# Heads in pairs, masks on VectorE and normalisation on ScalarE in two attention loops

## The chip, the cores and the metric

The kernel runs on one core of a Trainium2 chip. The metric is device time in microseconds (us) of one launch. Five engines work in parallel and meet through semaphores only: TensorE (PE, matmuls and transposes), VectorE (DVE), ScalarE (ACT), GpSimd (POOL) and SyncE (SP, which here only issues transfers). Each engine takes its own instructions strictly in the order in which they are written: an instruction that waits holds back all that stand behind it on that engine.

## What is computed

A tensor x of 4 batches x 256 rows x 256 features goes through five blocks, each added to x. The change touches two of them, with 16 heads of 128 features each; the layer norms ahead of them and the other blocks stay.

```
context attention: q = x @ wq; k, v = x @ wk, x @ wv (4 key heads, shared by 4 query heads each)
    q, k = rms_norm(q), rms_norm(k); k_ctx, v_ctx from 64 context rows, k_ctx normed too
    q, k rotated (q * cos + rotate_half(q) * sin); keys = [k_ctx, k]; values = [v_ctx, v]
    probs = softmax(q . keys / sqrt(128) + causal mask on the 256 own keys); out = probs @ values @ wo
plain attention: q, k, v = h @ wq + bq, h @ wk + bk, h @ wv + bv (16 heads each)
    q, k rotated; probs = softmax(q . k / sqrt(128), causal); out = probs @ v @ wo + bo
```

## The kernel before

Both loops run over n, 16 groups of four heads of one batch (4 batches x 4 groups), and in a group over four slots j, one head each. The first and the last group are written out, the 14 between them are a hardware loop. A head is 256 query rows, held as two tiles (t = 0, 1) of 128 partitions. Each fp32 operand is split into an fp16 high and an fp16 low part (`..._hi` on ScalarE, a copy that rounds, and `..._lo` on VectorE, the value less the high part), and each product is three fp16 matmuls (`PASSES`).

The work on one head is a chain over all engines, written so that four heads are in flight. In slot j:

- TensorE, context loop: `score(j+1)` (L845), `prob_turn(j)` (L866, transposes of the probabilities), in slots 0 and 1 the key and value projection of the next group, `q_turn(j+2)`, `out_project(j-1)`, `q_project` of the next group, `attend(j)` (L879).
- VectorE, context loop: `row_max(j+1)` (L1130: two reductions over PSUM and a small product, the bias of the exponential), `prob_lo(j)`, `q_lo(j+2)`, in slot 2 `k_lo`, `q_rope(j+3)` (L1114), `row_inv(j+1)` (L1140: a reciprocal of the row sums and the scaling of the second row tile's 320 probabilities), `out_lo(j)`, and in slot 0 `k_rows`, in slot 1 `v_lo` for the next group's keys and values.
- ScalarE, context loop: `prob_hi(j)`, `q_hi(j+2)`, `exponent(j+1)` (L991), `prob_norm(j+1)` (L1001: the first row tile's 192 probabilities), `out_hi(j)` (L1024), `q_squares` of the next group, a share of a later block's weights (`piece_hi`). In slot 0, `q_hi`, `k_squares` stand between the exponential and `prob_norm`, in slot 1 `v_hi`.
- GpSimd: sum of the rotated halves (`rope_sum`), inverse square roots, residual sums and the low parts of later weights.

In the plain loop VectorE's slot is `raw(j+3)` (projection plus bias), `v_lo`, `prob_lo(j)`, `row_max(j+1)`, `qk_lo(j+2)`, `rope_sin(j+3)`, `row_inv(j+1)`, `out_lo(j)`; ScalarE's is `v_hi`, `prob_hi(j)`, `qk_hi(j+2)`, `exponent(j+1)`, `out_hi(j)`, `prob_norm(j+1)`. Here `out_hi` stands ahead of `prob_norm`. TensorE's is `prob_turn(j)`, `score(j+1)`, `turn(j+2)`, `out_project(j-1)`, `attend(j)`, `project` of the next group.

The causal mask is added by TensorE before the change: the identity times a bf16 mask is written into the score bank first, two matmuls of 128 columns for each head (L857, L1410), and the score products accumulate on it.

## Time and profile before

| | |
|---|---|
| median of 3 runs | 855.28 us (852.56 to 855.56) |
| the profiled execution, its own time | 853.88 us |
| its span, first to last instruction | 852.1 us |
| mean granted TensorE clock | 0.964 of full speed |
| busy in the span: PE / DVE / ACT / POOL | 715.2 / 721.1 / 551.1 / 533.1 us |

The context loop lies at about 108 to 445 us of the span, the plain loop at about 470 to 780 us. Busy time of VectorE and TensorE counts an instruction from its start to its end as recorded; the next instruction of the same engine often starts before that end, so the distance between two starts is what an instruction costs its engine. A line of the timeline names the start, the duration, the engine, the line of the kernel, the operation and its tiles, and in brackets how long the engine stood idle before it and for whom.

### The profile page before, as it was taken

The numbers are of one execution on the slowest core, as the hardware profiler recorded it, in microseconds if no ns is written. First come the engines' busy times: TensorE is split into PE (matmuls) and PEld (weight loads), VectorE is DVE, ScalarE is ACT, GpSimd is POOL, SyncE is SP. The second block draws the span as 40 slices with busy tenths as digits, with TensorE's granted clock in tenths as the row PEclk, the third lists the DMA queues.
The fourth block names the chain that finished last, engine by engine and source line by source line (L and its number), as shares of the span: only waits on it lengthen the run. The fifth ranks groups of instructions, "written<-read, shape, count | busy, mean of one in ns | idle before, by whom it ended". The sixth has DMA issues, their size and how long they took to land. (4 is left out here: it accounts for less than half of the span.)

```text
span 852.1 us, 26127 instructions
## 1 busy us (share of the span) xinstructions
PE 715.2 (84%) x7477; PEld 597.5 (70%) x7477; DVE 721.1 (85%) x1856; ACT 551.1 (65%) x1683; POOL 533.1 (63%) x660
## 2 busy tenths in 40 slices
PE   2244489999999999999965799999999999994777
PEld 1033477777777777777744688888888888883455
DVE  5988678888888888888867899999999999996687
ACT  4551367887888888778863466766666666664623
POOL 4641256777677777667753877777777777774232
PEclk9998699999999999999997999999999999998789
DMA  8300100000000000000004000000000000000000
GB/s 299 98 1 13 32 2 27 25 25 25 25 25 25 25 25 25 25 25 25 25 26 112 7 9 7 6 6 6 6 6 9 9 6 6 6 7 26 1 26 26
DMA packets 32270, 23.55 MB, mean 28 GB/s; under 512 B 6768, under 2 KB 30448, under 8 KB 31728
## 3 DMA queue, kind: packets, MB, share of 16 engines
q1 hardware_dynamic: 32240, 23.17, 9.4%
q8 instruction: 16, 0.26, 0.1%
q14 instruction: 14, 0.11, 0.0%
HBM read 22.11 MB, written 1.05 MB: 27 GB/s over the span
## 5 line engine op out<-in xcount | busy, mean ns | idle before, releaser
L1383 PE MATMUL ps<-w_fqkv,hT 128*128 (+1 forms) x768 | 141.7, 277 | 5.5 <-DVE vpair L1589 3.9
L1386 PE MATMUL ps<-w_fqkv,hT 128*128 (+1 forms) x768 | 136.3, 222 | 0.0
L1717 POOL TENSOR_TENSOR rope_a<-qk_raw,tab_cos 128x512 f32<-128x512 f32 x64 | 81.6, 1274 | 44.2 <-DVE qk_raw L1582 43.0
L1724 POOL TENSOR_TENSOR rope_a<-rope_a,rope_b 128x512 f32<-128x512 f32 x64 | 81.4, 1272 | 34.5 <-DVE rope_b L1599 34.5
L1383 PEld LDWEIGHTS ps<-w_fqkv,hT 128*128 (+1 forms) x768 | 76.0, 99 | 17.2 <-DVE vpair L1589 3.4
L997 ACT ACTIVATE prob<-ps,exp_bias,small 128x192 f32<-128x192 f32 (+1 forms) x128 | 71.2, 560 | 18.3 <-DVE exp_bias L1138 16.3
L1247 POOL TENSOR_TENSOR rope_b<-rope_b 128x256 f32<-128x256 f32 x64 | 46.6, 728 | 50.7 <-DVE rope_b L1122 50.7
L1386 PEld LDWEIGHTS ps<-w_fqkv,hT 128*128 (+1 forms) x768 | 76.0, 99 | 2.3
L888 PE MATMUL ps<-probT,vpair 128*128 128x128 f16 (+1 forms) x768 | 64.1, 233 | 11.6 <-DVE probT L1155 10.2
L888 PEld LDWEIGHTS ps<-probT,vpair 128*128 (+1 forms) x768 | 52.8, 98 | 20.2 <-DVE probT L1155 17.9
L1509 ACT ACTIVATE prob<-ps,neg_max 128x128 f32<-128x128 f32 (+1 forms) x128 | 52.7, 417 | 16.5 <-DVE neg_max L1614 15.5
L1501 ACT ACTIVATE qkT<-ps 128x512 f16<-128x512 f32 x64 | 38.2, 597 | 38.8 <-PE ps L1399 38.7
L861 PE MATMUL ps<-kT,qkT 128*128 (+2 forms) x576 | 63.3, 238 | 0.0
L1599 DVE TENSOR_TENSOR rope_b<-qk_raw,tab_sin 128x512 f32<-128x512 f32 x64 | 60.3, 942 | 0.0
L1582 DVE SCALAR_TENSOR_TENSOR qk_raw<-w_xkv,ps 128x512 f32<-128x512 f32 x64 | 43.7, 683 | 17.9 <-PE ps L1386 15.8
L830 PE MATMUL ps<-w_xq_moe,hT 128*128 (+1 forms) x768 | 55.2, 222 | 0.0
L901 PE MATMUL ps<-w_xo,oT 128*128 (+1 forms) x384 | 53.4, 274 | 2.0 <-DVE oT L1161 0.9
L1452 PE MATMUL ps<-w_fo,oT 128*128 (+1 forms) x384 | 52.4, 273 | 1.1 <-DVE oT L1638 1.1
L830 PEld LDWEIGHTS ps<-w_xq_moe,hT 128*128 (+1 forms) x768 | 48.8, 99 | 1.6
L1134 DVE TENSOR_REDUCE neg_max<-ps 128x1 f32<-128x192 f32 (+1 forms) x128 | 47.9, 416 | 1.8 <-PE ps L861 0.4
L1235 POOL TENSOR_TENSOR small<-small,neg_half 128x2 f32<-128x2 f32 x64 | 45.2, 707 | 5.0
L1161 DVE TENSOR_TENSOR oT<-ps,oT 128x256 f16<-128x256 f32 x64 | 27.2, 425 | 24.4 <-ACT oT L1028 24.4
(230 smaller groups left out, 2254.9 us busy)
## 6 DMA issues: line engine op xcount, KB each, us to landing
w_fo<-in_L_xattn_wq SPq DMA_DIRECT2D x2, 1024.0 KB, 10.7
w_fo<-in_L_xattn_wo SPq DMA_DIRECT2D x2, 1024.0 KB, 5.4
piece<-in_L_ffn_wq SPq DMA_DIRECT2D x16, 128.0 KB, 2.2
piece<-in_L_ffn_wk SPq DMA_DIRECT2D x16, 128.0 KB, 2.3
piece<-in_L_ffn_wv SPq DMA_DIRECT2D x16, 128.0 KB, 2.2
piece<-in_L_ffn_wo SPq DMA_DIRECT2D x16, 128.0 KB, 2.3
piece<-in_L_ffn_we SPq DMA_DIRECT2D x32, 64.0 KB, 1.8
x<-in_x SPq DMA_DIRECT2D x1, 1024.0 KB, 5.7
```

Of the source, the lines that this page charges most:

```text
L830: last = nc.tensor.matmul(q_rows[j % 2][:, P * t:P * t + P], hT[:, a, c, bass.ds(b * S + t * P, P)], m.w_xq[:, w, c, bass.ds(h * HD, HD)], ...
L861: last = nc.tensor.matmul(bank(2, at, at + width), m.qkT[:, j % 2, a, P * t:P * t + P], m.kT[:, n % 2, w, k0:k0 + width], start=False, sto ...
L888: last = nc.tensor.matmul(ps_o[:, o0:o0 + w_], m.vpair[:, n % 2, a, t], m.probT[:, j % 2, w, p0:p0 + w_], start=(t == 2 and i == 0), stop= ...
L901: last = nc.tensor.matmul(bank(5, 256 * t, 256 * t + 256), m.oT[:, j % 2, a, P * t:P * t + P], m.w_xo[:, w, h], start=(j == 0 and i == 0 a ...
L997: nc.scalar.activation(m.prob[:, j % 2, a0:a1], bank(2, a0, a1), ACT.Exp, bias=m.exp_bias[:, j % 2, t:t + 1], scale=rq[:, j, t:t + 1], acc ...
L1383: nc.tensor.matmul(bank(j % 2, 256 * t, 256 * t + 256), rows, m.w_fqkv[:, w, c, 0:2, bass.ds(h * HD, HD)], start=(c == 0 and i == 0), stop ...
L1386: last = nc.tensor.matmul(bank(2, P * t, P * t + P), rows, m.w_fqkv[:, w, c, 2, bass.ds(h * HD, HD)], start=(c == 0 and i == 0), stop=(c = ...
L1452: last = nc.tensor.matmul(bank(6, 256 * t, 256 * t + 256), m.oT[:, j % 2, a, P * t:P * t + P], m.w_fo[:, w, h], start=(j == 0 and i == 0 a ...
L1509: nc.scalar.activation(m.prob[:, j % 2, a0:a1], bank(4, a0, a1), ACT.Exp, bias=m.neg_max[:, j % 2, t:t + 1], accum_out=m.row_sum[:, j % 2, ...
L1599: nc.vector.tensor_tensor(by_half(m.rope_b[:, j % 2]), by_half(qk_raw[j % 2])[:, :, ::-1, :], m.tab_sin[:].rearrange("p t k (a d) -> p (t ...
L1717: nc.gpsimd.tensor_tensor(m.rope_a[:, j % 2], qk_raw[j % 2], m.tab_cos[:].rearrange("p t k d -> p t (k d)"), ALU.mult).then_inc(s["ra"], 1)
L1724: nc.gpsimd.tensor_tensor(m.rope_a[:, j % 2], m.rope_a[:, j % 2], m.rope_b[:, j % 2], ALU.add).then_inc(s["rope"], 1)
```

## The change

- Context loop: queries are projected, rotated, transposed and split for two heads at once (`jp`, a pair), with matmuls of 256 columns instead of 128 (`q_project`) and instructions of 512 columns instead of 256 (`q_rope`, `q_hi`, `q_lo`, `rope_sum`). The squares of q lose their accumulating form on ScalarE: one 512-column square is written, and VectorE reduces it (`q_rope`).
- The key tile is laid out in 448 columns with the context's keys twice, so that both row tiles' scores are one product each (192 and 320 columns); `k_turn` has four transposes instead of three.
- Both loops: the mask matmuls go. `row_max` on VectorE adds the mask while it takes the maximum: an instruction that reads scores (PSUM) and mask (SBUF), writes the masked scores to `prob`, and accumulates the maximum, for each row tile, behind a one-column memset. The exponential then reads and writes `prob` instead of reading PSUM.
- Both loops: both row tiles are normalised on ScalarE; `row_inv` on VectorE is the reciprocal alone.
- Plain loop: values are projected for two heads at once (`v_project`, 256 columns), and `v_hi` and `v_lo` run once a pair. The q and k part of `project` signals by itself.

```diff
+    mask = sb("mask", [P, 4 * P])
+    max_gate = sb("max_gate", [P, 1])
     neg_max = sb("neg_max", [P, 2, 2])
     exp_bias = sb("exp_bias", [P, 2, 2])
     row_sum = sb("row_sum", [P, 2, 2])
     inv_sum = sb("inv_sum", [P, 2, 2])
-    norm_sum = sb("norm_sum", [P, 2, 1])
...
-                for t in range(3):
-                    last = nc.tensor.transpose(bank(6, P * t, P * t + P), k_a[:, t], m.ident)
+                for t, at in ((0, 128), (1, 64), (1, 256), (2, 384)):
...
+            def q_project(n, jp, t):
+
+                b, h = n // G, (n % G) * G + 2 * jp
+                kp = 2 * n + jp
+                if t == 0:
+                    done(pe, s["ra"], kp - 1)
+                    done(pe, s["rb"], kp - 1)
+                for c in range(C):
+                    for i, (a, w) in enumerate(PASSES):
+                        last = nc.tensor.matmul(q_rows[jp][:, 256 * t:256 * t + 256],
+                                                hT[:, a, c, bass.ds(b * S + t * P, P)],
+                                                m.w_xq[:, w, c, bass.ds(h * HD, 2 * HD)],
+                                                start=(c == 0 and i == 0), stop=(c == C - 1 and i == 2))
+                if t == 1:
+                    last.then_inc(s["q"], 1)
...
-                for t, diagonal, spans in ((0, 0, ((0, 64, 128), (128, 0, 64))), (1, 384, ((192, 0, 320),))):
-
-                    nc.tensor.matmul(bank(2, diagonal, diagonal + P), m.ident_bf[:], m.causal_bf[:],
-                                     start=True, stop=False, skip_group_check=True)
...
+                for t, (a0, a1) in enumerate(halves_of_scores):
+                    q0 = 256 * (j % 2) + P * t
                     for i, (a, w) in enumerate(PASSES):
...
-            def slots(n, first, last):
+            def slots(n, first, left):
                 for j in range(4):
-                    if not (last and j == 3):
+                    if j < 3 or left >= 1:
                         score(n + (j + 1) // 4, (j + 1) % 4)
                     prob_turn(n, j)
-                    if j == 0 and not last:
+                    if j == 0 and left >= 1:
                         kv_project(n + 1, 0)
-                    if not (last and j >= 2):
-                        q_turn(n + (j + 2) // 4, (j + 2) % 4)
+                    if j == 0:
+                        q_turn(n, 1)
+                    if j == 2 and left >= 1:
+                        q_turn(n + 1, 0)
                     if not (first and j == 0):
                         out_project(n - (j == 0), (j - 1) % 4)
-                    if j == 1 and not last:
+                    if j == 1 and left >= 1:
                         kv_project(n + 1, 1)
-                    if j == 2 and not last:
+                    if j == 2 and left >= 1:
                         k_turn(n + 1)
-                    if not last:
-                        q_project(n + 1, j)
+                    if j < 3 and left >= 1:
+                        q_project(n + 1, int(j > 0), int(j != 1))
+                    if j == 3 and left >= 2:
+                        q_project(n + 2, 0, 0)
                     attend(n, j)
...
+            def q_squares(n, jp):
+
+                kp = 2 * n + jp
+                act.wait_ge(s["q"], kp + 1)
+                done(act, s["sqs"], kp)
+                nc.scalar.activation(squares, q_rows[jp], ACT.Square, scale=MEAN_SQ).then_inc(s["sq"], 1)
...
-                for t, (a0, a1) in enumerate(((0, 192), (192, 512))):
-                    nc.scalar.activation(m.prob[:, j % 2, a0:a1], bank(2, a0, a1), ACT.Exp,
+                for t, (a0, a1) in enumerate(halves_of_scores):
+                    nc.scalar.activation(m.prob[:, j % 2, a0:a1], m.prob[:, j % 2, a0:a1], ACT.Exp,
                                          bias=m.exp_bias[:, j % 2, t:t + 1], scale=rq[:, j, t:t + 1],
                                          accum_out=m.row_sum[:, j % 2, t:t + 1]).then_inc(s["exp"], 1)
...
                 act.wait_ge(s["inv"], k + 1)
-                nc.scalar.activation(m.prob[:, j % 2, 0:192], m.prob[:, j % 2, 0:192], ACT.Copy,
-                                     scale=m.inv_sum[:, j % 2, 0:1]).then_inc(s["norm0"], 1)
+                for t, (a0, a1) in enumerate(halves_of_scores):
+                    nc.scalar.activation(m.prob[:, j % 2, a0:a1], m.prob[:, j % 2, a0:a1], ACT.Copy,
...
+            def q_rope(n, jp):
+
+                kp = 2 * n + jp
+                rows = q_rows[jp].rearrange("p (t d) -> p t d", t=4)
+                dve.wait_ge(s["sq"], kp + 1)
+                done(dve, s["qT"], kp - 1)
+                done(dve, s["rope"], kp)
+                nc.vector.tensor_tensor(qa[jp], rows, tabq_cos, ALU.mult).then_inc(s["ra"], 1)
+                nc.vector.tensor_tensor(halves(qb), swap_halves(rows), halves(tabq_sin), ALU.mult).then_inc(s["rb"], 1)
+                done(dve, s["exp"], 4 * kp - 4)
+                sums = rq[:, 2 * jp:2 * jp + 2].rearrange("p h t -> p t h")
+                nc.vector.tensor_reduce(sums, squares.rearrange("p (t h d) -> p t h d", t=2, h=2), AX.X,
+                                        ALU.add).then_inc(s["sqs"], 1)
...
             def row_max(n, j):
+
                 k = 4 * n + j
                 dve.wait_ge(s["score"], k + 1)
-                for t, (a0, a1) in enumerate(((0, 192), (192, 512))):
-                    nc.vector.tensor_reduce(m.neg_max[:, j % 2, t:t + 1], bank(2, a0, a1), AX.X, ALU.max,
-                                            negate=True).then_inc(s["max"], 1)
+                done(dve, s["pT"], k - 1)
+                nc.vector.memset(m.max_gate[:], 0.0)
+                for t, (a0, a1) in enumerate(halves_of_scores):
+                    nc.vector.tensor_tensor_reduce(m.prob[:, j % 2, a0:a1], bank(2, a0, a1), m.mask[:, a0:a1], 1.0, -3e38,
+                                                   ALU.add, ALU.max,
+                                                   m.neg_max[:, j % 2, t:t + 1]).then_inc(s["max"], 1)
                 dve.wait_ge(s["max"], 2 * k + 2)
-                dve.wait_ge(s["rq"], k + 1)
-                nc.vector.tensor_tensor(m.exp_bias[:, j % 2], m.neg_max[:, j % 2], rq[:, j], ALU.mult).then_inc(s["bias"], 1)
+                dve.wait_ge(s["rq"], 2 * n + j // 2 + 1)
+                nc.vector.scalar_tensor_tensor(out=m.exp_bias[:, j % 2], in0=m.neg_max[:, j % 2], scalar=-1.0,
+                                               in1=rq[:, j], op0=ALU.mult, op1=ALU.mult).then_inc(s["bias"], 1)
 
             def row_inv(n, j):
                 k = 4 * n + j
                 dve.wait_ge(s["exp"], 2 * k + 2)
-                done(dve, s["norm0"], k - 1)
-                done(dve, s["norm1"], k - 1)
+                done(dve, s["norm"], 2 * k - 2)
                 nc.vector.reciprocal(m.inv_sum[:, j % 2], m.row_sum[:, j % 2]).then_inc(s["inv"], 1)
-
-                dve.wait_ge(s["inv"], k + 1)
-                nc.vector.tensor_scalar(m.prob[:, j % 2, 192:512], m.prob[:, j % 2, 192:512],
-                                        m.inv_sum[:, j % 2, 1:2], None, ALU.mult, ALU.add,
-                                        accum_out=m.norm_sum[:, j % 2, 0:1]).then_inc(s["norm1"], 1)
...
-                    if not (last and j >= 2):
-                        q_lo(n + (j + 2) // 4, (j + 2) % 4)
+                    if j == 0:
+                        q_lo(n, 1)
                     if j == 2 and not last:
+                        q_lo(n + 1, 0)
                         k_lo(n + 1)
-                    if not (last and j >= 1):
-                        q_rope(n + (j + 3) // 4, (j + 3) % 4)
+                    if j % 2 and not last:
+                        q_rope(n + 1, j // 2)
                     if not (last and j == 3):
...
+            def rope_sum(n, jp):
+                kp = 2 * n + jp
+                pool.wait_ge(s["ra"], kp + 1)
+                pool.wait_ge(s["rb"], kp + 1)
+                nc.gpsimd.tensor_tensor(qa[jp], qa[jp], qb, ALU.add).then_inc(s["rope"], 1)
...
+            def v_project(n, jp, t):
+
+                b, h = n // G, heads(n) + 2 * jp
+                if t == 0:
+                    done(pe, s["vlo"], 2 * n + jp)
+                for c in range(C):
+                    for i, (a, w) in enumerate(PASSES):
+                        last = nc.tensor.matmul(bank(2, 256 * t, 256 * t + 256), hT[:, a, c, bass.ds(b * S + t * P, P)],
+                                                m.w_fqkv[:, w, c, 2, bass.ds(h * HD, 2 * HD)],
+                                                start=(c == 0 and i == 0), stop=(c == C - 1 and i == 2))
+                if t == 1:
+                    last.then_inc(s["v"], 1)
...
                         project(n + 1, j)
+                        v_project(n + 1, j // 2, j % 2)
...
-                nc.scalar.activation(m.prob[:, j % 2, 0:P], m.prob[:, j % 2, 0:P], ACT.Copy,
-                                     scale=m.inv_sum[:, j % 2, 0:1]).then_inc(s["norm0"], 1)
+                for t, (a0, a1, _m0) in enumerate(rows_of_scores):
+                    nc.scalar.activation(m.prob[:, j % 2, a0:a1], m.prob[:, j % 2, a0:a1], ACT.Copy,
+                                         scale=m.inv_sum[:, j % 2, t:t + 1]).then_inc(s["norm"], 1)
...
-                for t, (a0, a1) in enumerate(((0, 128), (128, 384))):
-                    nc.vector.tensor_reduce(m.neg_max[:, j % 2, t:t + 1], bank(4, a0, a1), AX.X, ALU.max,
-                                            negate=True).then_inc(s["max"], 1)
+                done(dve, s["pT"], k - 1)
+                nc.vector.memset(m.max_gate[:], 0.0)
+                for t, (a0, a1, m0) in enumerate(rows_of_scores):
+                    nc.vector.tensor_tensor_reduce(m.prob[:, j % 2, a0:a1], bank(4, a0, a1),
+                                                   m.mask[:, m0:m0 + a1 - a0], -1.0, 3e38,
+                                                   ALU.add, ALU.min,
+                                                   m.neg_max[:, j % 2, t:t + 1]).then_inc(s["max"], 1)
```

VectorE's slot 3 of the context loop's first group, before. `neg_max` is the negated row maximum, `tab_cos` and `tab_sin` the rotation tables:

```order
L1134 TENSOR_REDUCE neg_max<-ps 128x1 x2
L1138 TENSOR_TENSOR exp_bias<-neg_max,small 128x2
L1155 TENSOR_TENSOR probT<-ps,probT 128x512
L1127 TENSOR_TENSOR qkT<-ps,qkT 128x256
L1121 TENSOR_TENSOR rope_b<-ps,tab_cos 128x256
L1122 TENSOR_TENSOR rope_b<-ps,tab_sin 128x256
L1145 RECIPROCAL inv_sum<-row_sum 128x2
L1148 TENSOR_SCALAR prob,norm_sum<-prob,inv_sum 128x320
L1161 TENSOR_TENSOR oT<-ps,oT 128x256
```

and the same slot on the same engine now (the ISA rows are the masked maximum and the read of its accumulator):

```order
L1133 MEMSET max_gate 128x1
L1135 ISA prob,neg_max<-ps,mask 128x192
L1135 ISA neg_max 128x1
L1135 ISA prob,neg_max<-ps,mask 128x320
L1135 ISA neg_max 128x1
L1140 SCALAR_TENSOR_TENSOR exp_bias<-neg_max,small 128x2
L1152 TENSOR_TENSOR probT<-ps,probT 128x512
L1115 TENSOR_TENSOR rope_b<-ps,tab_cos 128x512
L1116 TENSOR_TENSOR qk_raw<-ps,tab_sin 128x512
L1119 TENSOR_REDUCE small<-xn 128x2x2
L1147 RECIPROCAL inv_sum<-row_sum 128x2
L1158 TENSOR_TENSOR oT<-ps,oT 128x256
```

The scaling of `prob` has left VectorE, so nothing stands between the reciprocal and `oT`. The rotation covers two heads here and in slot 1 and is gone from slots 0 and 2, which have the 512-column `q_lo` in its place.

ScalarE in the same slot, before (`probT` is `prob_hi`, `oT` is `out_hi`):

```order
L1012 ACTIVATE probT<-ps 128x512
L989 ACTIVATE qkT<-ps 128x256
L997 ACTIVATE prob,row_sum<-ps,exp_bias,small 128x192
L997 ACTIVATE prob,row_sum<-ps,exp_bias,small 128x320
L1005 ACTIVATE prob<-prob,inv_sum 128x192
L1028 ACTIVATE oT<-ps 128x256
L981 ACTIVATE xn,small<-ps 128x128 x2
L1022 ACTIVATE w_fo<-piece 128x256
```

and now:

```order
L1010 ACTIVATE probT<-ps 128x512
L994 ACTIVATE prob,row_sum<-prob,exp_bias,small 128x192
L994 ACTIVATE prob,row_sum<-prob,exp_bias,small 128x320
L1003 ACTIVATE prob<-prob,inv_sum 128x192
L1003 ACTIVATE prob<-prob,inv_sum 128x320
L1026 ACTIVATE oT<-ps 128x256
L1020 ACTIVATE w_fo<-piece 128x256
```

The second scaling, of 320 columns, has moved in ahead of `oT`; the two squares of 128 columns are gone from this slot (one of 512 stands in slots 0 and 2).

## Rows read from the trace of the kernel before

**Rows 1.** Windows of both loops: start, end, length, busy us (instructions) per engine, clock, DMA
```profile
130.00:430.00 300.00, 285.10 (x3218) 236.60 (x3215) 254.36 (x754) 239.68 (x896) 209.63 (x342) 1.00 0.09 25
490.00:770.00 280.00, 278.08 (x2997) 246.62 (x2995) 260.12 (x651) 191.96 (x547) 208.07 (x223) 1.00 0.03 7
```

**Rows 2.** Timeline of VectorE in the context loop
```profile
283.82 0.42 DVE L1127 TENSOR_TENSOR qkT<-ps,qkT 128x256 f16<-128x256 f32 x1 [1.29 <-ACT qkT L989]
...
304.89 0.42 DVE L1127 TENSOR_TENSOR qkT<-ps,qkT 128x256 f16<-128x256 f32 x1 [1.28 <-ACT qkT L989]
...
317.35 0.15 DVE L1145 RECIPROCAL inv_sum<-row_sum 128x2 f32<-128x2 f32 x1
317.54 0.55 DVE L1148 TENSOR_SCALAR_CACHE_REDUCE prob<-prob,inv_sum 128x320 f32<-128x320 f32 x1
...
318.29 0.42 DVE L1161 TENSOR_TENSOR oT<-ps,oT 128x256 f16<-128x256 f32 x1 [0.20 <-ACT oT L1028]
318.63 0.75 DVE L1134 TENSOR_REDUCE neg_max<-ps 128x1 f32<-128x192 f32 x2
319.42 0.54 DVE L1138 TENSOR_TENSOR exp_bias<-neg_max,small 128x2 f32<-128x2 f32 x1
319.88 0.68 DVE L1155 TENSOR_TENSOR probT<-ps,probT 128x512 f16<-128x512 f32 x1
320.48 0.41 DVE L1127 TENSOR_TENSOR qkT<-ps,qkT 128x256 f16<-128x256 f32 x1
...
321.47 0.15 DVE L1145 RECIPROCAL inv_sum<-row_sum 128x2 f32<-128x2 f32 x1
```

**Rows 3.** Timeline of ScalarE in the same slot
```profile
317.54 0.46 ACT L1005 ACTIVATE prob<-prob,inv_sum 128x192 f32<-128x192 f32 x1 [0.86 <-DVE inv_sum L1145]
317.90 0.36 ACT L1028 ACTIVATE oT<-ps 128x256 f16<-128x256 f32 x1
...
319.00 0.60 ACT L1012 ACTIVATE probT<-ps 128x512 f16<-128x512 f32 x1
```

**Rows 4.** Waits in the context loop's window: total us, times, longest
```profile
DVE oT L1161 <- ACT oT L1028: 21.3, 57, 0.7
```

**Rows 5.** Timeline of TensorE, context loop
```profile
301.56 0.60 PE L876 MATMUL ps<-const,prob 128*128 128x128 f32 x4
...
304.03 0.41 PE L842 MATMUL ps<-const,rope_b 128*128 128x128 f32 x2
...
310.44 0.83 PE L830 MATMUL ps<-w_xq_moe,hT 128*128 x12
...
311.11 0.99 PE L888 MATMUL ps<-probT,vpair 128*128 128x256 f16 x12
```

**Rows 6.** Groups of instructions: busy us, mean ns, idle before
```profile
L665 DVE TENSOR_REDUCE small<-w_fqkv 128x1 f32<-128x512 f32 x4 | 2.5, 676 | 0.0
...
L1599 DVE TENSOR_TENSOR rope_b<-qk_raw,tab_sin 128x512 f32<-128x512 f32 x64 | 60.3, 942 | 0.0
```

**Rows 7.** Timeline of VectorE in the plain loop
```profile
601.36 0.15 DVE L1622 RECIPROCAL inv_sum<-row_sum 128x2 f32<-128x2 f32 x1
...
606.07 0.15 DVE L1622 RECIPROCAL inv_sum<-row_sum 128x2 f32<-128x2 f32 x1
...
607.99 0.55 DVE L1632 TENSOR_TENSOR probT<-ps,probT 128x384 f16<-128x384 f32 x1
608.45 0.61 DVE L1614 TENSOR_REDUCE neg_max<-ps 128x1 f32<-128x128 f32 x2
609.07 0.69 DVE L1606 TENSOR_TENSOR qkT<-ps,qkT 128x512 f16<-128x512 f32 x1
...
620.34 0.15 DVE L1622 RECIPROCAL inv_sum<-row_sum 128x2 f32<-128x2 f32 x1
```

**Rows 8.** Timeline of ScalarE behind the reciprocal at 606.07
```profile
606.26 0.41 ACT L1517 ACTIVATE prob<-prob,inv_sum 128x128 f32<-128x128 f32 x1 [0.58 <-DVE inv_sum L1622]
```

**Rows 9.** Timeline of TensorE behind it
```profile
606.85 0.52 PE L1426 MATMUL ps<-const,prob 128*128 128x128 f32 x3
```

280 lines of the change are left out of this document (114 added, 166 removed).

## The prediction

> **What bounds the kernel now.** I read the windows of the two attention loops first. In the context loop TensorE is busy 285 of 300 us and VectorE 254, in the plain loop TensorE 278 of 280 and VectorE 260, at full clock [rows 1]. Shares that high on two engines say that relieving one may leave the other, and not what a head's time is made of. So I went on to the timelines of one group of four heads.
>
> A group of the context loop takes 304.89 - 283.82 = 21.07 us [rows 2]. VectorE starts one instruction after another with hardly a gap, apart from two kinds: 1.28 us in slot 0 ahead of `q_lo`, where it waits for TensorE's `q_turn` by way of ScalarE, and a gap ahead of each `out_lo` (oT, L1161) for ScalarE's `out_hi`, 0.20 us in slot 3 [rows 2] and 21.3 us over 57 heads, 0.37 each [rows 4]. The second is the important one. Behind the reciprocal at 317.35 ScalarE starts its scaling at 317.54 and `out_hi` at 317.90 [rows 3], and `out_lo` starts at 318.29: 0.19 + 0.36 + 0.39 = 0.94 us in which VectorE has 0.75 us of its own, the 320-column scaling and the reciprocal [rows 2]. So each slot of VectorE holds a round trip through ScalarE, and until now VectorE's share of the normalisation filled it.
>
> The plain loop has 620.34 - 601.36 = 18.98 us a group, 4.75 a head [rows 7]. Its round is: reciprocal to `prob_turn` 606.85 - 606.07 = 0.78 [rows 7, 9], from there to `prob_lo` 1.14, then 0.46 for it and 0.62 for the maximum, 0.61 for `qk_lo` (its 0.69 less the usual overlap of 0.08), and `rope_sin`. That has 0.94 us on average [rows 6], 0.86 from start to start by the same overlap. Together 4.47; the rest up to 4.75 is TensorE, which is busy 99% [rows 1] and sets the pace of some heads.
>
> **Prices.** VectorE with one PSUM input: 256 columns 0.33 us from start to start (320.48 to 321.47 is three of them), 512 columns 0.60 (319.88 to 320.48) [rows 2]: 1.05 ns a column and 0.06. A reduction of 512 columns has 676 ns [rows 6], as the two-input instruction of that size has (0.68), so 0.60 too. ScalarE's scaling of 192 columns has 0.46 us and is followed after 0.36 [rows 3], that of 128 has 0.41 [rows 8]: 0.8 ns a column, so 320 columns 0.56 and 0.46 to the next, 256 columns 0.51.
>
> The masked maximum stands in no row. Nearest are the two-input instructions: 192 and 320 columns at 0.27 + 0.40 = 0.67. The accumulating scaling of 320 columns has 0.55 [rows 2] where the line above gives 0.48, so 0.07 more for each; with a memset and the handing of the result to the bias I take 0.95 against 0.79 now (318.63 to 319.42), bounds 0.67 and, at two passes over the columns, 1.5. For the plain loop's 128 and 256 columns I take 0.80 against 0.62, bounds 0.53 and 1.2.
>
> **Context loop, VectorE's slots.** Scaling off VectorE: no gain, because its time lay in the round trip, and the trip grows. ScalarE now does 192 and 320 columns ahead of `out_hi`: 0.19 + 0.36 + 0.46 + 0.39 = 1.40 instead of 0.94, so +0.46 in each slot, 1.84 a group. The maximum: 4 x 0.16 = 0.64. Query work: now 0.99 for each head (`q_lo`, two rotations), 3.96 a group. After it, for each pair, 0.60 (`q_lo`) + 1.20 (rotations) + 0.60 (the new reduction of the squares) = 2.40, so 4.80: +0.84. Pairing saves 0.06 an instruction, and the reduction costs ten times that. `k_lo` has 128 columns more: +0.13. Sum +3.45.
>
> Against it stand the idle times that the longer slots fill. The excess over 0.20 us ahead of `out_lo`, (0.37 - 0.20) x 4 = 0.68, goes. The 1.28 us of slot 0 stays for the most part: from the reciprocal (321.47 less a group is 300.40) to `q_lo` it is 4.49 us now. Then: scalings to `prob_turn` 0.19 + 0.36 + 0.56 + 0.09 = 1.20; `prob_turn` and key projection 304.03 - 301.56 = 2.47 [rows 5]; four transposes instead of two and `q_hi` of 512 columns (0.60 by [rows 3]) about 1.3: 4.97. VectorE is there after 1.40 + 0.34 + 0.19 (the loop's turn) + 0.95 + 0.46 + 0.60 = 3.94, so it idles 1.03 instead of 1.28, 0.25 less. Net 3.45 - 0.68 - 0.25 = +2.5 a group, and over the 14 looped groups and the two written out, which count for one and a half, +39 us.
>
> **TensorE and ScalarE there.** The mask matmuls, 2 x 128 columns a head, and wider q matmuls: nothing, since TensorE's slots have slack in the new order. The cover is VectorE's round; were it gone, the masks would be worth 0.11 a head and the width nothing: 12 matmuls of 128 columns take 311.11 - 310.44 = 0.67, 56 ns each [rows 5], with their weight loads hidden, which is a matter of columns, and those stay. By the Trainium skill, "TensorE: Matmul & The Clock Gate", Back-to-back issue gap, a sustained stream takes about 81 ns for a matmul of 128 columns with its load, so that half as many at double width would save over 0.3 us a head; the row has 56, so the sum goes without. ScalarE loses two accumulating squares and gains a scaling, about even. GpSimd has half as many small powers.
>
> **Plain loop.** Reciprocal to `prob_turn`: 0.19 + 0.31 + 0.51 + 0.09 = 1.10, from 0.78. Then 1.14 + 0.46 + 0.80 + 0.61 and `rope_sin`, whose 0.86 is 0.60 where GpSimd does not run beside it; I take 0.73, as GpSimd starts earlier relative to it (q and k signal before the values). Sum 4.84 a head against 4.75, +0.1 over 62 heads: +6 us. The ends are 4.71 and 4.97, and 4.64, TensorE's present pace less 0.11, if the round is no bound at all: -7 to +14. VectorE's `v_lo` in pairs and the earlier signal fall into time in which it waits for `prob_lo` anyway.
>
> **Around the loops**: three more table instructions of VectorE ahead of the first layer norm's use, +1. The mask on GpSimd is made in a pause.
>
> **Sum.** 853.9 (the profiled execution's own time) + 39 + 6 + 1 = 900; the median of the runs shown is 1.4 higher, so 901. What the sum rests on is the order on ScalarE, which is written out; what moves it is the masked maximum.
>
> **Rivals.**
> *Load decides.* If the loops follow the work of the busiest engine, VectorE loses the scaling and its read (0.55 + 0.08) and gains 0.16 + 0.21 + 0.03 a head, -0.23 x 62 = -14 in the context loop, and TensorE loses 0.11 a head in the plain one, -7: 834. For it speak the high shares; against it the gap ahead of `out_lo` in every head. It decides if ScalarE's second scaling ends before VectorE is free. Chance 0.12.
> *Half the price*: the round trip's 1.84 a group is hidden (the reciprocal comes early enough by the scaling that is gone) and the plain loop stands still. 901 - 29 - 6 = 866, some 870 with waits. Chance 0.12.
> *The masked maximum takes two passes*: 512 and 384 columns more at 1.05 ns, 0.94 for a head of each loop, x 62 = +58: 959. No row has this instruction. Chance 0.08.
> *Nothing changes* within 0.5%, about what a measurement of this kernel can tell from no change: chance 0.03.
>
> **Numbers.** The forecast has 0.65, its own range 880 to 925 (maximum -9 to +15, plain loop -13 to +8). The range to 8 in 10 goes down over the half price and part of the way to the two passes: 866 to 935. Slower by over 0.5%: 0.65 + 0.12 + 0.08 = 0.85; faster 0.12.
>
> **What would show it.** In the profile after: `out_lo` about 1.4 us behind the reciprocal, with 1.0 or more of idle time ahead of it in nearly every head of the context loop (wrong if it stays at 0.4); a context group of 23.6 us, the slots with the rotation longest; the masked maximum with its reads at 0.95 from the memset to the bias (wrong if over 1.3); q matmuls of 256 columns at 110 ns or so, no gain; the plain group at 19.0 to 19.9, with the two scalings on ScalarE between reciprocal and `prob_turn`, and TensorE idle there. VectorE's busy share would fall while the span grows. A context group below 21 us would refute the forecast.

## The result, and the profile after

The changed kernel has a median of 893.5 us (893.2 to 896.7, 4 runs) against 855.0 (852.6 to 855.6): ratio 1.0465, 95% interval 1.0433 to 1.0496. It is slower, within 8 us of the forecast. Its profiled execution took 893.59 us, with a span of 891.8.

Where the 39.7 us of span lie can be read from the reciprocals of the row sums, 64 in each loop (line, duration min/median/max in ns, first to last start in us):

```profile
L1147 DVE RECIPROCAL inv_sum<-row_sum x64: 147/150/167, 115.0 to 482.6; 128x2 f32<-128x2 f32 x64
L1633 DVE RECIPROCAL inv_sum<-row_sum x64: 152/158/166, 519.5 to 812.0; 128x2 f32<-128x2 f32 x64
```

The same two rows of before:

```profile
L1145 DVE RECIPROCAL inv_sum<-row_sum x64: 148/151/166, 112.1 to 440.3; 128x2 f32<-128x2 f32 x64
L1622 DVE RECIPROCAL inv_sum<-row_sum x64: 150/152/166, 476.7 to 774.6; 128x2 f32<-128x2 f32 x64
```

So the context loop went from 328.2 to 367.6 us, +39.4; the plain loop from 297.9 to 292.5, -5.4; and what lies around them grew by 5.7 (2.9 ahead of the first reciprocal, 0.5 between the loops, 2.3 behind the last). The plain loop's gain is larger inside it: a group takes 18.47 us where it took 18.98, but the last four heads take 14.62 from first to last reciprocal where they took 12.49, in part at a granted clock of 0.86 (800 to 812 us). Run 7 has 13.43 there, at 0.99 to 1.00.

A window of each loop, which answer to [rows 1]; the plain loop starts 43 us later than before, so its window is 530 to 790 us here. Over the whole span TensorE is now busy 701.9 us and VectorE 664.4:

```profile
130.00:430.00 300.00, 246.65 (x2323) 193.21 (x2321) 208.40 (x665) 225.31 (x648) 166.55 (x226) 1.00 0.08 23
530.00:790.00 260.00, 258.39 (x2423) 220.24 (x2422) 215.14 (x645) 198.72 (x548) 201.07 (x211) 1.00 0.03 7
```

In 300 us of the context loop TensorE is busy 247 us instead of 285 and VectorE 208 instead of 254. Part of that is that fewer groups fit in: 12.6 of 23.76 us instead of 14.2 of 21.07. For each group VectorE's busy time went from 17.9 to 16.5 us and TensorE's from 20.0 to 19.5. So VectorE was relieved, TensorE hardly, and the group became 2.69 us longer: neither's busy time alone sets its pace. The timeline of VectorE in slots 3 to 0 and into slot 1, which answers to [rows 2], shows what does (start, duration, idle time before and its releaser):

```profile
303.21 0.15 DVE L1147 RECIPROCAL inv_sum<-row_sum 128x2 f32<-128x2 f32 x1
304.60 0.42 DVE L1158 TENSOR_TENSOR oT<-ps,oT 128x256 f16<-128x256 f32 x1 [1.24 <-ACT oT L1026]
305.22 0.06 DVE L1133 MEMSET max_gate<- 128x1 f32 x1 [0.20 <-PE ps L873]
...
306.17 0.16 DVE L1140 SCALAR_TENSOR_TENSOR exp_bias<-neg_max,small 128x2 f32<-128x2 f32 x1
...
308.59 0.69 DVE L1125 TENSOR_TENSOR qkT<-ps,qkT 128x512 f16<-128x512 f32 x1 [1.66 <-ACT qkT L987]
309.20 0.16 DVE L1147 RECIPROCAL inv_sum<-row_sum 128x2 f32<-128x2 f32 x1
310.60 0.42 DVE L1158 TENSOR_TENSOR oT<-ps,oT 128x256 f16<-128x256 f32 x1 [1.24 <-ACT oT L1026]
...
312.24 0.35 DVE L1135 CUSTOM_DVE_ANT_0 prob<-ps,mask 128x192 f32<-128x192 f32 x1
312.27 0.06 DVE L1133 MEMSET max_gate<- 128x1 f32 x1
312.52 0.08 DVE L1135 DVE_READ_ACCUMULATOR2_ANT neg_max<- 128x1 f32 x1
312.52 0.49 DVE L1135 CUSTOM_DVE_ANT_0 prob<-ps,mask 128x320 f32<-128x320 f32 x1
...
313.05 0.44 DVE L1140 SCALAR_TENSOR_TENSOR exp_bias<-neg_max,small 128x2 f32<-128x2 f32 x1
...
315.21 0.67 DVE L1119 TENSOR_REDUCE small<-xn 128x4 f32<-128x512 f32 x1
315.80 0.15 DVE L1147 RECIPROCAL inv_sum<-row_sum 128x2 f32<-128x2 f32 x1
...
332.35 0.69 DVE L1125 TENSOR_TENSOR qkT<-ps,qkT 128x512 f16<-128x512 f32 x1 [1.66 <-ACT qkT L987]
```

VectorE has nothing between the reciprocal (303.21, 309.20) and `out_lo` (304.60, 310.60): it stands idle for 1.24 us each time. A group is 332.35 - 308.59 = 23.76 us long. ScalarE in that gap ([rows 3] of before):

```profile
303.39 0.91 ACT L1003 ACTIVATE prob<-prob,inv_sum 128x192 f32<-128x192 f32 x2 [1.10 <-DVE inv_sum L1147]
304.21 0.36 ACT L1026 ACTIVATE oT<-ps 128x256 f16<-128x256 f32 x1
```

Both scalings stand ahead of `out_hi`, and `out_lo` follows it after 0.39 us. The waits of that loop, 130 to 440 us, answer to [rows 4] (total us, times, longest):

```profile
DVE oT L1158 <- ACT oT L1026: 64.6, 52, 1.2
...
PE ps L873 <- ACT prob L1003: 25.7, 26, 1.1
DVE qkT L1125 <- ACT qkT L987: 22.0, 13, 2.0
```

The wait for `out_hi` has tripled, and TensorE now waits for the scalings too. In the plain loop (VectorE, [rows 7] of before) a group is 658.86 - 640.38 = 18.48 us:

```profile
640.38 0.16 DVE L1633 RECIPROCAL inv_sum<-row_sum 128x2 f32<-128x2 f32 x1
...
642.38 0.69 DVE L1597 SCALAR_TENSOR_TENSOR vpair<-ps,vpair 128x512 f16<-128x512 f32 x1 [0.51 <-ACT vpair L1505]
642.99 0.55 DVE L1638 TENSOR_TENSOR probT<-ps,probT 128x384 f16<-128x384 f32 x1
643.46 0.29 DVE L1624 CUSTOM_DVE_ANT_0 prob<-ps,mask 128x128 f32<-128x128 f32 x1
...
644.02 0.69 DVE L1614 TENSOR_TENSOR qkT<-ps,qkT 128x512 f16<-128x512 f32 x1
644.62 0.69 DVE L1607 TENSOR_TENSOR rope_b<-qk_raw,tab_sin 128x512 f32<-128x512 f32 x1
645.22 0.16 DVE L1633 RECIPROCAL inv_sum<-row_sum 128x2 f32<-128x2 f32 x1
...
647.38 0.56 DVE L1638 TENSOR_TENSOR probT<-ps,probT 128x384 f16<-128x384 f32 x1 [0.66 <-ACT probT L1535]
...
658.86 0.16 DVE L1633 RECIPROCAL inv_sum<-row_sum 128x2 f32<-128x2 f32 x1
```

### The profile page after: what moved, and what is told of

The parts are those of the page before. It is cut to its first block and busy times, and to the rows that moved or that the text cites. A ratio compares the mean times of both kernels' runs of the same rounds, so it can differ in the third digit from the quotient of the medians.

```text
span 891.8 us, 22956 instructions
## 1 busy us (share of the span) xinstructions
PE 701.9 (79%) x6277; PEld 559.0 (63%) x6277; DVE 664.4 (74%) x1889; ACT 585.2 (66%) x1523; POOL 516.5 (58%) x567
## 5 line engine op out<-in xcount | busy, mean ns | idle before, releaser
L994 ACT ACTIVATE prob<-prob,exp_bias,small 128x192 f32<-128x192 f32 (+1 forms) x128 | 75.6, 592 | 41.0 <-DVE exp_bias L1140 41.0
L1383 PE MATMUL ps<-w_fqkv,hT 128*128 (+1 forms) x768 | 96.7, 275 | 1.5 <-DVE hT L244 1.5
L1383 PEld LDWEIGHTS ps<-w_fqkv,hT 128*128 (+1 forms) x768 | 72.3, 98 | 11.8 <-DVE hT L244 1.9
L1003 ACT ACTIVATE prob<-prob,inv_sum 128x192 f32<-128x192 f32 (+1 forms) x128 | 58.0, 500 | 30.8 <-DVE inv_sum L1147 30.0
L1247 POOL TENSOR_TENSOR rope_b<-rope_b,qk_raw 128x512 f32<-128x512 f32 x32 | 40.4, 1264 | 61.1 <-DVE qk_raw L1116 61.1
L885 PE MATMUL ps<-probT,vpair 128*128 128x128 f16 (+1 forms) x768 | 63.9, 233 | 13.5 <-DVE probT L1152 13.3
L1519 ACT ACTIVATE prob<-prob,neg_max 128x128 f32<-128x128 f32 (+1 forms) x128 | 57.1, 447 | 25.0 <-DVE neg_max L1624 23.0
L885 PEld LDWEIGHTS ps<-probT,vpair 128*128 (+1 forms) x768 | 53.5, 98 | 24.6 <-DVE probT L1152 21.7
L873 PE MATMUL ps<-const,prob 128*128 128x128 f32 x256 | 40.5, 281 | 32.9 <-ACT prob L1003 32.8
L1273 POOL TENSOR_TENSOR w_fqkv<-xn,w_fqkv 128x256 f32 (+1 forms) x48 | 32.1, 670 | 48.1 <-ACT w_fqkv L1020 43.6
L1270 POOL TENSOR_TENSOR xn<-piece,ws_row 128x256 f32<-128x256 f32 x64 | 46.6, 728 | 12.9 <-DMA piece<-in_L_ffn_wo 11.5
L1396 PE MATMUL ps<-w_fqkv,hT 128*128 (+1 forms) x384 | 53.0, 275 | 0.0
L1638 DVE TENSOR_TENSOR probT<-ps,probT 128x384 f16<-128x384 f32 x64 | 35.4, 553 | 23.4 <-ACT probT L1535 23.4
```

The costliest lines, as they stand in the source:

```text
L873: last = nc.tensor.transpose(ps_pT[:, at:at + P], pr[:, src:src + P], m.ident)
L885: last = nc.tensor.matmul(ps_o[:, o0:o0 + w_], m.vpair[:, n % 2, a, t], m.probT[:, j % 2, w, p0:p0 + w_], start=(t == 2 and i == 0), stop= ...
L994: nc.scalar.activation(m.prob[:, j % 2, a0:a1], m.prob[:, j % 2, a0:a1], ACT.Exp, bias=m.exp_bias[:, j % 2, t:t + 1], scale=rq[:, j, t:t + 1],
L1003: nc.scalar.activation(m.prob[:, j % 2, a0:a1], m.prob[:, j % 2, a0:a1], ACT.Copy, scale=m.inv_sum[:, j % 2, t:t + 1]).then_inc(s["norm"], 1)
L1383: last = nc.tensor.matmul(bank(j % 2, 256 * t, 256 * t + 256), hT[:, a, c, bass.ds(b * S + t * P, P)], m.w_fqkv[:, w, c, 0:2, bass.ds(h * ...
L1519: nc.scalar.activation(m.prob[:, j % 2, a0:a1], m.prob[:, j % 2, a0:a1], ACT.Exp, scale=-1.0, bias=m.neg_max[:, j % 2, t:t + 1], accum_out ...
```

## Experiments

Medians over 3 rounds, with the ratio to the kernel before and its 95% interval; "loop" is the distance from the first to the last reciprocal in the profiled execution. In the diffs, `-` is the changed kernel unless another is named.

**1. The context loop's scaling in two halves again.**

```diff
 # ScalarE, context loop, prob_norm
-                for t, (a0, a1) in enumerate(halves_of_scores):
-                    nc.scalar.activation(m.prob[:, j % 2, a0:a1], ... scale=m.inv_sum[:, j % 2, t:t + 1])
+                nc.scalar.activation(m.prob[:, j % 2, 0:192], ... scale=m.inv_sum[:, j % 2, 0:1])
 # VectorE, row_inv, behind the reciprocal
+                nc.vector.tensor_scalar(m.prob[:, j % 2, 192:512], ... m.inv_sum[:, j % 2, 1:2], None, ALU.mult,
+                                        ALU.add, accum_out=m.norm_sum[:, j % 2, 0:1])
```

> The changed kernel, but in the context loop the scaling of the second row tile (320 columns) is VectorE's again, as before the change; the plain loop stays as changed. Round-trip theory (each slot of VectorE holds reciprocal, ScalarE's scalings, out_hi, out_lo, and the second scaling on ScalarE lengthens it by 0.46 us): the distance from reciprocal to oT goes from 1.39 back to about 0.94 us, the context group from 23.76 to about 22.0, 893.5 - 1.8 x 15.5 = about 866 us. Load theory (the loop follows how much work VectorE has): 0.63 us more work for each of 62 heads, 893.5 + 39 = 932 us, or no change at 893 where VectorE has slack but the scaling was not the cause.

869.6 us, ratio 1.0173 (1.0136 to 1.0210): 24 us less than the changed kernel. The context loop is 345.9 us, 21.7 less. VectorE; the last line is one whole group later:

```profile
302.27 0.15 DVE L1150 RECIPROCAL inv_sum<-row_sum 128x2 f32<-128x2 f32 x1
...
303.22 0.42 DVE L1166 TENSOR_TENSOR oT<-ps,oT 128x256 f16<-128x256 f32 x1 [0.20 <-ACT oT L1028]
...
324.42 0.15 DVE L1150 RECIPROCAL inv_sum<-row_sum 128x2 f32<-128x2 f32 x1
```

`out_lo` is back at 0.95 behind the reciprocal although VectorE has more to do. This group is 22.15 us, 1.61 shorter; most of the others take 21.9 to 22.4. The load theory had this kernel at 932 and falls: the second scaling's place on ScalarE is the largest single part of the loss. The edit shortens two trips at once, from the reciprocal to `out_lo` and from the reciprocal to TensorE's `prob_turn`, and doesn't tell them apart; the next run bears on that.

**2. `out_hi` ahead of the scalings.**

```diff
-                    if not (last and j == 3):
-                        prob_norm(n + (j + 1) // 4, (j + 1) % 4)
                     out_hi(n, j)
+                    if not (last and j == 3):
+                        prob_norm(n + (j + 1) // 4, (j + 1) % 4)
```

> The changed kernel, but in the context loop ScalarE does out_hi(j) ahead of prob_norm(j+1), the order that the plain loop has. All instructions and their sizes are the same. Round-trip theory: the idle time of 1.24 us ahead of oT in each slot goes, up to 5 us a group, until TensorE with about 17.5 us of work a group (or VectorE with as much) sets the pace: a group of 18.5 to 20 us, 815 to 845 us in all, faster than both kernels. Rival (the loop is slow for VectorE's added reduction and masked maximum, not for the order on ScalarE): no more than 1% from 893 us. A second rival, that the scalings now come too late for TensorE's prob_turn and the wait only moves there: 870 us or more.

890.2 us (883.7 to 893.8), ratio 1.044 (1.0402 to 1.0477). I had hoped for far more. The profiled execution was the fastest of the four (883.7), so its rows tell the places and not the size. ScalarE, then TensorE's waits of its context loop:

```profile
304.13 0.38 ACT L1026 ACTIVATE oT<-ps 128x256 f16<-128x256 f32 x1 [0.68 <-PE ps L885]
```

```profile
PE ps L873 <- ACT prob L1003: 35.4, 54, 1.1
```

The reciprocal was there at 303.32; ScalarE waits until about 304.1 for TensorE's `attend` (L885) in order to do `out_hi`, and the scalings stand behind it. `prob_turn` then waits for them in 54 heads instead of 26. The wait for the round trip was not removed, it changed hands.

**3. The same, and `q_project` behind `attend` on TensorE**, so that `out_hi` is ready sooner.

```diff
+                    attend(n, j)
                     if j < 3 and left >= 1:
                         q_project(n + 1, int(j > 0), int(j != 1))
...
-                    attend(n, j)
```

> The changed kernel with out_hi ahead of the scalings on ScalarE (as the run before with that order) and, on TensorE in the context loop, q_project moved behind attend. Theory: with out_hi first the trip through ScalarE has moved from VectorE to TensorE, which after attend(j) and score(j+2) has nothing until out_hi and both scalings are done (3.3 us of idle time a group ahead of prob_turn). Putting 0.66 us of projection in that place fills up to 2.6 us a group: from 23.0 to 20.5-21.5, 850 to 868 us. Rival: prob_turn waits for the exponential and the reciprocal rather than for out_hi's place in line, and the projection only comes later: no less than 885 us.

880.5 us, ratio 1.031 (1.0274 to 1.0346): between the two theories. `out_lo` waits only in slot 0 now (0.42 us there), but `attend` has moved nearer to `prob_lo` and waits for it, 26.3 us over 33 heads, and `q_lo` still waits 2.15 us in each group. Of the loss of 38.5 us this order gives back 13. So the wait ahead of `out_lo` alone is not what the scaling costs: with it nearly gone, most of the loss stays.

**4. The squares accumulated on ScalarE again**, four of 128 columns for a pair, VectorE's reduction gone.

```diff
-                nc.scalar.activation(squares, q_rows[jp], ACT.Square, scale=MEAN_SQ).then_inc(s["sq"], 1)
+                for t in range(2):
+                    for hp in range(2):
+                        at = 256 * t + P * hp
+                        last = nc.scalar.activation(squares[:, at:at + P], q_rows[jp][:, at:at + P], ACT.Square,
+                                                    scale=MEAN_SQ, accum_out=rq[:, 2 * jp + hp, t:t + 1])
...
-                nc.vector.tensor_reduce(sums, squares.rearrange("p (t h d) -> p t h d", t=2, h=2), AX.X,
-                                        ALU.add).then_inc(s["sqs"], 1)
```

> The changed kernel, but the sums of squares of q are again accumulated by ScalarE (four squares of 128 columns a pair) and VectorE's reduction of 512 columns is gone. My forecast priced the reduction at 0.60 us in VectorE's round, twice a group: 1.2 x 15.5 = 19, so 875 us. Rival: the slots with the rotation are held by something else (ScalarE, GpSimd), and the reduction costs nothing: 890 us or more, since ScalarE gets about 0.5 us a pair.

879.2 us, ratio 1.0297 (1.0263 to 1.0331): 14 us less; the loop 356.0, 11.6 less. A group has 324.11 - 301.41 = 22.70 us, 1.06 less, of which two reductions at 0.59 would be 1.18. The cost of taking ScalarE's accumulation away is shown.

**5. Both together.**

> The changed kernel, with two parts of the context loop put back together: the 320-column scaling on VectorE and the squares accumulated on ScalarE. Put back alone, the first gave 893.5 - 869.6 = 24 us and the second 893.5 - 879.2 = 14. Theory of two separate causes (round trip through ScalarE; VectorE's added reduction): they add up, 855 (852 to 858), and the 5 us left above the old context loop with the new plain loop (849.9) are the masked maximum. Rival, one cause seen twice (both only shorten what stands between two maxima, and the one makes the other's time idle): not over 30 together, 863 or more. Rival that wider matmuls and instructions of the pairs are a gain hidden so far: 850 or less.

861.9 us, ratio 1.0079 (1.0054 to 1.0104): 31.6 us less than the changed kernel, where 24 + 14 would be 38. It lies between the two theories' numbers: two causes, mostly separate, that overlap by a sixth. VectorE, one group:

```profile
311.11 0.69 DVE L1130 TENSOR_TENSOR qkT<-ps,qkT 128x512 f16<-128x512 f32 x1 [1.85 <-ACT qkT L997]
311.72 0.15 DVE L1153 RECIPROCAL inv_sum<-row_sum 128x2 f32<-128x2 f32 x1
...
312.94 0.42 DVE L1169 TENSOR_TENSOR oT<-ps,oT 128x256 f16<-128x256 f32 x1 [0.48 <-ACT oT L1035]
...
318.69 0.42 DVE L1169 TENSOR_TENSOR oT<-ps,oT 128x256 f16<-128x256 f32 x1 [0.56 <-ACT oT L1035]
...
333.37 0.16 DVE L1153 RECIPROCAL inv_sum<-row_sum 128x2 f32<-128x2 f32 x1
```

21.65 us. The rest has become idle time ahead of `out_lo` in two slots (0.48 and 0.56) and ahead of `q_lo` (1.85).

**6. Pairs alone**: as 5, and the context loop's masks on TensorE again.

```diff
+                    nc.tensor.matmul(bank(2, 384 * t, 384 * t + P), m.ident_bf[:], m.causal_bf[:], start=True, stop=False)
...
-                    nc.vector.tensor_tensor_reduce(m.prob[:, j % 2, a0:a1], bank(2, a0, a1), m.mask[:, a0:a1], ...)
+                    nc.vector.tensor_reduce(m.neg_max[:, j % 2, t:t + 1], bank(2, a0, a1), AX.X, ALU.max, negate=True)
...
-                    nc.scalar.activation(m.prob[:, j % 2, a0:a1], m.prob[:, j % 2, a0:a1], ACT.Exp,
+                    nc.scalar.activation(m.prob[:, j % 2, a0:a1], bank(2, a0, a1), ACT.Exp,
```

> As the run with scaling and squares put back, and the context loop's masks on TensorE again with the plain maximum on VectorE: of the change in the context loop only the pairs of query heads (256-column matmuls, 512-column instructions) and the 448-column key tile are left. The changed plain loop stays. If the masked maximum costs 4 to 5 us, as putting it alone into the old context loop did, and if pairs alone are worth nothing: 850 (847 to 853), beside 849.9 of the old context loop with the changed plain loop. Rival, pairs gain (fewer instructions, TensorE's slots the bound again): 845 or less. Rival, pairs cost (q_lo and the rotation in two slots only, so that the slots are uneven): 855 or more.

865.6 us, ratio 1.0106 (1.0075 to 1.0136). Taking the mask off VectorE did not help; its loop is 339.1 us against 338.4 of run 5. The rival was right: pairs cost, 865.6 - 849.9 = 16 us beside the next run, 12 of them in the loop (339.1 against 327.3). The 448-column key tile is still in this kernel, so its fourth transpose and the 0.13 us of `k_lo` in each group, about 2 us in all, are counted with the pairs. VectorE, and below it ScalarE at the same place:

```profile
312.39 0.68 DVE L1170 TENSOR_TENSOR probT<-ps,probT 128x512 f16<-128x512 f32 x1
315.21 0.69 DVE L1141 TENSOR_TENSOR qkT<-ps,qkT 128x512 f16<-128x512 f32 x1 [2.14 <-ACT qkT L1007]
```

```profile
314.58 0.60 ACT L1007 ACTIVATE qkT<-ps 128x512 f16<-128x512 f32 x1 [0.88 <-PE ps L852]
```

and TensorE ahead of it:

```profile
310.95 0.63 PE L886 MATMUL ps<-const,prob 128*128 128x128 f32 x4
311.48 0.92 PE L817 MATMUL ps<-w_xkv,ctxT 128*128 x6
312.32 1.41 PE L817 MATMUL ps<-w_xkv,hT 128*128 x12
```

Slot 0 has the key projection on TensorE, then four transposes, then ScalarE's 512 columns, and no rotation on VectorE any more that could fill the time: 2.14 us idle, where before it was 1.28 [rows 2].

**7. Context loop of before, changed plain loop.**

> The context loop as before the change, the plain loop as changed (the mask tile is made on GpSimd ahead of the context loop). By the trace the changed plain loop is 3.8 us shorter, so about 851 us. Rival (my forecast's term for the plain loop): 855 + 6 = 861 us. Either way, what is left to 893.5 is the context loop's.

849.9 us (848.4 to 850.8, 9 runs), ratio 0.9953 (0.9936 to 0.9969). The plain loop's part of the change alone is a gain of about 4 us, 292.3 us from first to last reciprocal where it was 297.9.

**8. As 7, masks on VectorE in the context loop.** In this kernel the two column ranges of the first row tile are each started anew in the score bank, so that some of its scores differ from the reference's; the number and size of the operations is what the change has.

```diff
 # context loop of before
-                    nc.tensor.matmul(bank(2, diagonal, diagonal + P), m.ident_bf[:], m.causal_bf[:], ...)
...
-                    nc.vector.tensor_reduce(m.neg_max[:, j % 2, t:t + 1], bank(2, a0, a1), AX.X, ALU.max, negate=True)
+                    nc.vector.tensor_tensor_reduce(m.prob[:, j % 2, a0:a1], bank(2, a0, a1), m.mask[:, a0:a1], 1.0, -3e38,
+                                                   ALU.add, ALU.max, m.neg_max[:, j % 2, t:t + 1])
```

> The context loop as before but for one part of the change, the masks: no mask matmuls on TensorE, the masked maximum on VectorE (0.81 us from its start to the bias in the changed kernel's trace, the reductions had 0.79), the exponential from the masked scores; the plain loop as changed. Theory, that masks on VectorE are neutral there and the loss is all in the scaling and the reduction: 850 us, within 3. Rival A, TensorE's 0.11 us a head is on the path: 843 us. Rival B, the masked maximum or the exponential's SBUF source (0.55 against 0.51 us) costs: 855 to 860 us.

854.5 us, ratio 1.0000 (0.9987 to 1.0013), 4.6 more than run 7. That is hardly the price of the masked maximum: from one group's first reciprocal to the next it has 21.10 us, as before has 21.08 and run 7 has 21.08. Of the 4.5 us by which its loop is longer than run 7's, 3.1 lie in the last group, from its first to its last reciprocal, and 1.0 in the first two. In the last, ScalarE stands 2.36 us for a transfer of a later block's weights and holds `prob_hi` back behind it:

```profile
436.46 0.42 ACT L1022 ACTIVATE w_fqkv<-piece 128x256 f16<-128x256 f32 x1 [2.36 <-DMA piece<-in_L_ffn_wo]
```

Run 7 has no such wait there. That is one execution of each, where the medians differ by 4.6 us; whether the transfer is late in every execution, and why, is open.

**9. The plain loop's 256-column scaling on VectorE again**, in the changed kernel and in run 7.

```diff
 # plain loop: ScalarE scales columns 0:128 only; VectorE, behind the reciprocal
+                nc.vector.tensor_scalar(m.prob[:, j % 2, P:3 * P], ... m.inv_sum[:, j % 2, 1:2], None, ALU.mult,
+                                        ALU.add, accum_out=m.norm_sum[:, j % 2, 0:1])
```

> The changed kernel, but in the plain loop the second scaling (256 columns) is VectorE's again; the context loop stays as changed. If the round reciprocal, scalings, prob_turn, prob_hi, prob_lo, maximum, reciprocal sets the plain loop's pace, the distance from reciprocal to prob_turn falls from 1.08 to 0.78 us and the group from 18.48 to about 17.6 (TensorE's work), so 880 to 885 us. If VectorE's load decides, 0.4 us more for each of 62 heads comes on top: over 905 us.

> The context loop as before, the plain loop as changed but with its second scaling on VectorE: the two that each gained, 849.9 - 5.6 = about 844 us, faster than both kernels. Rival, that the gain of the second was noise or was due to the pace of the other loop: 850 us.

887.9 us, ratio 1.0395 (1.0349 to 1.0441), and 843.5 us, ratio 0.9860 (0.9838 to 0.9882). Both 6 us less than without: the larger scaling is better left on VectorE in this loop too. The first gained less than expected (880 to 885): its group is 18.06 us, not 17.6. In its trace `prob_turn` comes 0.30 us sooner behind the reciprocal (645.06 - 644.28 = 0.78 instead of 1.08), and only 0.10 a head of that is gained. The second beats both kernels.

> The same with the plain loop's 256-column scaling back on VectorE, which gave 5.6 and 6.5 us in two kernels: 844 if pairs are worth nothing (841 to 847), below 840 if they gain, which would make it the fastest of all kernels here.

With the pairs of run 6: 857.7 us, ratio 1.0027 (1.0005 to 1.0049), 8 less than run 6 and well above 844. Pairs are a loss here as well.

**10. The fastest kernel, with `out_hi` ahead of the context loop's scaling** (the diff of run 2, in the context loop of before).

> The fastest kernel so far (context loop of before, changed plain loop with its larger scaling on VectorE, 843.5), with ScalarE's out_hi ahead of its 192-column scaling in the context loop. The 21 us that VectorE waits for out_hi in the kernel before go down, TensorE's prob_turn comes 0.30 us later. Theory that the head's round goes over the wait for out_hi: up to 57 x 0.3 = 17 us less, 827 to 835. Rival, as in the changed kernel, where the same move only handed the wait to prob_turn: 840 to 850. I hold the rival the likelier.

844.1 us, ratio 0.9867 (0.9831 to 0.9903): no difference from 843.5. VectorE's wait for `out_hi` falls from 21.2 to 14.7 us in the window 130 to 430 us, and ScalarE has a new one in its place, again for `attend`:

```profile
ACT oT L1033 <- PE ps L893: 30.9, 51, 1.2
...
DVE oT L1166 <- ACT oT L1033: 14.7, 28, 0.7
```

## Why the prediction came out as it did

**Context loop, +39 predicted, +39.4 measured.** The group grew by 23.76 - 21.07 = 2.69 us against 2.5. The terms one by one:

- Round trip: 310.60 - 309.20 = 1.40 us in every slot, as the sum of its parts said. With four scalings back, a group loses 1.61 of the 1.84 (run 1). Right.
- Query work: `q_lo` takes 0.61 (308.59 to 309.20) and the reduction 0.59 (315.21 to 315.80), as priced, and `k_lo` 0.61 where it took 0.48. Right.
- Masked maximum: predicted 0.95 with its reads, measured 313.05 - 312.24 = 0.81 where VectorE runs through, 0.95 only in slot 0 (305.22 to 306.17), behind a wait. So the term of 0.64 a group is about 0.2. It was mis-sized: the accumulator's read starts with the next instruction (both at 312.52) and the memset beside the first (312.27), and I had added them.
- Idle time of slot 0: predicted to shrink from 1.28 to 1.03, measured 1.66. The step that failed is the one that gave TensorE its old durations. From the reciprocal at 303.21 to `q_lo` it is 5.38 us instead of my 4.97; scalings 1.14 (1.20 said), transposes and `q_hi` 1.38 (1.3 said), but `prob_turn` and key projection 2.86 instead of 2.47:

```profile
304.35 0.66 PE L873 MATMUL ps<-const,prob 128*128 128x128 f32 x4 [1.14 <-ACT prob L1003]
304.87 0.91 PE L809 MATMUL ps<-w_xkv,ctxT 128*128 x6
305.70 1.41 PE L809 MATMUL ps<-w_xkv,hT 128*128 x12
307.21 0.63 PE L844 MATMUL ps<-const,rope_b 128*128 128x128 f32 x4
```

The four transposes take 0.52 from start to start, where before they took 0.44, the six matmuls behind them 0.83 instead of 0.62, and the twelve behind those 1.51 instead of 1.41, at the same granted clock of 1.00. Before them TensorE now stands idle for 1.14 us. That is 0.41 of the 0.63 us by which the idle time was misjudged. The other 0.22 is VectorE, which is ready 3.72 us behind the reciprocal and not 3.94 (308.59 - 1.66 - 303.21): behind the maximum of slot 0 the next instruction starts after 0.08 us, where I had 0.46.

With 1.80 + 0.20 + 0.82 + 0.13 - 0.68 + 0.38 = 2.65 the group is accounted for. The total agreed because two errors, -0.44 and +0.63, nearly cancelled, and that is luck: the forecast of 901 is closer to the truth than its parts were. It had help outside this loop too, where the plain loop came out 11 us shorter than forecast and the rest of the kernel 5 us longer. That TensorE's slots have slack and so cost nothing was right for its load, but its idle time lay in the wrong place, on the way to `q_lo`. Matmuls of 256 columns take 108 ns each (6 in 0.65 us, 308.33 to 308.98) against 56 for 128: double the width, double the time, no gain, as said. The Trainium skill, "TensorE: Matmul & The Clock Gate", Back-to-back issue gap, has 81 ns for a sustained matmul of 128 columns, from which I had estimated that width would pay over 0.3 us a head; by these rows it did not.

**Plain loop, +6 predicted, -5.4 measured.** The sign was wrong. The reciprocal to `prob_turn` is 641.46 - 640.38 = 1.08 (1.10 said), and the second scaling there has a price, but 0.1 us a head (run 9: 6 us) and not the 0.3 by which the trip grew. In the sum of the head two terms were too dear: the masked maximum takes 644.02 - 643.46 = 0.56, not 0.80, and is cheaper than the plain reductions at 0.62; and `rope_sin` takes 0.60, not 0.73. One was missed: in the slots with `v_hi` and `v_lo` it is 642.99 - 641.46 = 1.53 from `prob_turn` to `prob_lo`, since the pair's 512 columns stand ahead of `prob_hi` and `prob_lo`, against about 1.1 in the others, +0.2 a head, where I had the values hidden. Together 4.62 a head instead of 4.84. One sign failed too: TensorE was to stand idle ahead of `prob_turn`, and waits there for 0.5 us in all between 500 and 760 us. Which part of the change made this loop faster (the mask matmuls that are gone, the cheaper maximum, `rope_sin`) was not tested part by part; the shares are read from the trace.

`rope_sin` reads `qk_raw` and a table, both in SBUF:

```profile
L1607 DVE TENSOR_TENSOR rope_b<-qk_raw,tab_sin x64: 679/682/1364, 505.0 to 801.6; 128x512 f32<-128x512 f32 x64
```

Its median is 682 ns, where it was 959 before (mean 942 [rows 6]). In the plain group of [rows 7] it has 0.68 when no GpSimd instruction runs in its time and 0.96 to 1.09 when one does; now the projection signals q and k earlier, and the GpSimd instruction that was under way at the start of `rope_sin` has mostly ended by then (at 639.79, for one, GpSimd's has 0.05 us left). GpSimd instructions that start after it leave it at 0.68 and are the ones that grow: L1750 has 0.67 to 0.74 us beside it, where the same addition had 0.59 before. By the Trainium skill, "SBUF — State Buffer", Who interferes with whom, a VectorE instruction with two SBUF inputs contends with a GpSimd instruction that reads SBUF; these durations agree with that. I had taken half of this gain.

**Around the loops, +1 predicted, +5.7 measured.** 2.9 us ahead of the first reciprocal, where whole pairs must now be projected and rotated before the first score, and 2.3 behind the last of the plain loop. The first was not in my sum; the second is there in run 7 too (79.8 against 77.5 us), so it comes with the plain loop's change, and its cause is open. The first was not undone by itself, so its cause is argued and not shown: the kernels with pairs have their first reciprocal at 112.7 to 115.2 us, those without at 111.2 to 112.7.

**The rivals.** Load decides: refuted by run 1, which adds work to VectorE and gains 24 us. Half the price: the round trip is not hidden (1.24 us idle in each slot). Two passes of the masked maximum: 0.35 and 0.49 us for 192 and 320 columns, 1.1 ns for each column more, is one pass. What remains of the 39 us, by what giving it back brings in the loop: scaling 22, reduction 12, both together 29; pairs with their uneven slots and the wider key tile 11 (339.1 against 328.2 before); masks nothing (339.1 with them on TensorE, 338.4 without).

## What to carry to other kernels

Where an engine waits once in each round for a partner, its busy share says nothing about what work moved to the partner costs: write down the round trip from the instruction that starts it to the one that ends it, and keep work of one's own in it. Before moving an instruction, ask which idle time it fills; in the context loop the scaling was free on VectorE and 0.46 us a head on ScalarE. Another order on the same engine (runs 2, 3 and 10) mostly handed the wait to another partner. Putting two heads into one wider instruction saves only the fixed part of an instruction (0.06 us on VectorE, nothing on TensorE) and makes slots uneven, so that the slot with the longest chain loses its cover.
